# Recurrent layer over a gated scan: x handed over transposed, tanh in halves, half of the convolution on TensorE, 17 unrolled blocks

## What was changed

The kernel is new in nearly all its parts. x is laid out transposed before the launch, once plain (`xp`, channels by step and sequence) and once as `x4`, where four groups of 32 partitions hold the same 32 channels at four successive delays; the output leaves transposed and is turned back afterwards. A TensorE matmul with a 128 x 32 matrix of four stacked diagonals then sums four taps of 32 channels, so two such groups (`GROUPS`) do 8 taps in blocks 4 to 16 and 16, 12 or 8 in the first four; VectorE does the rest, and ScalarE and GpSimd none. Every matmul has 32 output channels (apart from those of the warm-up). `step` has 16 columns, not 48, and its tanh is two instructions of 128 x 16, one for each half of the channels, with a semaphore each. `y @ Wo` goes into the residual `x1` first, and layer 1's input is `Wx` times `x1` (before, `Wox` times `yT` was added to `Wx` times `xT`). The bias b is put into PSUM by ScalarE. GpSimd adds h to the residual. There are two blocks of 8 steps and 15 of 16, unrolled, and tables say after which step each piece of later work is issued.

```diff
-                n = 3 if s else 2
-                for m in range(HALVES):
-                    for k in range(HALVES):
-                        for j in range(4):
-                            rows = slice(j * QUARTER, (j + 1) * QUARTER)
-                            first = m * P + j * QUARTER
-                            last = nc.tensor.matmul(copies(c, m, s, n)[rows, :, :], Wh_sb[:, k, first:first + QUARTER],
-                                                    h[k].unsqueeze(1).broadcast_to([P, n, B]),
-                                                    start=False, stop=k == 1, skip_group_check=True)
-                last.then_inc(mm_ready, 1)
...
+LENGTHS = [8, 8] + [16] * 15
+STARTS = [sum(LENGTHS[:n]) for n in range(len(LENGTHS))]
...
+GROUPS = [2, 4, 4, 3] + [2] * (BLOCKS - 4)
+EARLY = 5
...
+AT_Z = {2: (0, 1, 2), 3: (12, 13, 14), 4: (25, 26, 27)}
+AT_OUTPUT = {1: (2, 3), 2: (13, 13), 3: (25, 25), 4: (38, 38)}
...
+def at_conv(n):
+    return AT_CONV.get(n, tuple(STARTS[n] - 64 + i for i in (6, 7, 9, 11, 13, 14, 15, 16)))
...
+            def load_pair(v):
+                first = STARTS[EARLY + 2 * v] * B - SLOT_HALO
+                if v >= SLOTS:
+                    for k in range(2):
+                        sp.wait_ge(conv_summed[k], EARLY + 2 * (v - SLOTS) + 2)
+                sp.dma_start(slots4[:, v % SLOTS, :, :], x4[:, :, first:first + SLOT_COLS]).then_inc(slot_in[v % SLOTS], 16)
...
+            load_early(0)
...
+            for n in range(BLOCKS):
+                v = n // 2
+                if n % 2 == 0 and 1 <= v < PAIRS:
+                    sp.wait_ge(h_ready[0], STARTS[n])
+                    load_pair(v)
+                    load_x(EARLY + 2 * v)
+                    load_x(EARLY + 2 * v + 1)
...
+            def add_h(n, c):
+                for m in range(2):
+                    pool.wait_ge(h_ready[m], STARTS[n] + (c + PIECE) // B)
+                acc = x1[:, n % RING, :, c:c + PIECE]
+                pool.tensor_tensor(acc, acc, h[:, n % RING, :, c:c + PIECE], ALU.add).then_inc(out_ready, 1)
...
+            def step(n, s, m):
+                g = STARTS[n] + s
+                act.wait_ge(mm_ready[m], 1 + g + 1 if m == 0 else g + 1)
+                if s == 0 and m == 0 and n >= RING:
+                    act.wait_ge(out_ready, parts_before(n - RING + 1))
+                cols = slice(s * B, (s + 1) * B)
+                nc.scalar.activation(h[:, n % RING, m, cols], rec_ps[n % 2][m][:, cols], ACT.Tanh).then_inc(h_ready[m], 1)
...
+            def conv_piece(n, i):
+                half, c, g = conv_pieces(n)[i]
+                if half == i == 0:
+                    if n < EARLY:
+                        pe.wait_ge(early_in[n], 16)
+                    else:
+                        pe.wait_ge(slot_in[pair_of(n) % SLOTS], 16 * (pair_of(n) // SLOTS + 1))
+                    pe.wait_ge(diag_ready, 1 if n == 0 else 2)
+                if c == g == 0:
+                    if 1 <= n <= 3:
+                        pe.wait_ge(conv_ready[half], n)
+                    elif n > 3:
+                        pe.wait_ge(conv_read[half], n - 3)
+                lo = max(c, 4 * B * g - STARTS[n] * B)
+                width = c + PIECE - lo
+                if width > 0:
+                    for q in range(TILES):
+                        hc = half * TILES + q
+                        last = nc.tensor.matmul(conv_ps[half][q * Q:(q + 1) * Q, lo:lo + width], diag[:, g, hc, :],
+                                                shifted(n, hc, lo - 4 * B * g, width), start=g == 0,
+                                                stop=g == GROUPS[n] - 1, skip_group_check=True)
+                if g == GROUPS[n] - 1 and c + PIECE == LENGTHS[n] * B:
+                    last.then_inc(conv_summed[half], 1)
...
+            def project(n, f, k):
+                if f == k == 0 and n > 0:
+                    pe.wait_ge(tanh_ready, n)
+                    pe.wait_ge(tail_step, TAIL * (n - 1) + TAIL - 1)
+                if f == 0:
+                    pe.wait_ge(conv_ready[k], n + 1)
+                w = LENGTHS[n] * BH
+                for c in range(TILES):
+                    at = f * N + c % 2 * Q
+                    src = by_batch(conv[:, n % CONV_RING, k, 0:LENGTHS[n] * B])[:, c // 2 * BH:(c // 2 + 1) * BH, :]
+                    nc.tensor.matmul(z_ps[c * Q:(c + 1) * Q, f * P:f * P + w].rearrange("p (b t) -> p b t", b=BH),
...
+            def outputs(n, m):
                 if m == 0:
+                    pe.wait_ge(y_ready, n + 1)
+                    if n == 0:
+                        pe.wait_ge(Wo_in, 32)
+                        pe.wait_ge(Wo_zeroed, 2)
+                        pe.wait_ge(bp_ready, 1)
+                    else:
+                        pe.wait_ge(x1_ready, 2 * n)
+                w = LENGTHS[n] * BH
+                to = x1_ps[:, m * 16 * B:m * 16 * B + LENGTHS[n] * B].rearrange("p (t b) -> p t b", b=B)
+                src = y[:, n % 2, 0:w].rearrange("p (b t) -> p t b", b=BH)
+                for j in range(2):
+                    for c in range(TILES):
+                        at = m * P + c * Q
+                        last = nc.tensor.matmul(to[c * Q:(c + 1) * Q, :, j * BH:(j + 1) * BH], Wo_sb[:, j, at:at + Q], src,
+                                                start=True, stop=True, skip_group_check=True)
+                if m == 1:
+                    last.then_inc(output_ready, 1)
...
+            def drive(n, i):
+                c, m, k = drive_pieces(n)[i]
+                if i == 0:
+                    pe.wait_ge(prefilled, 2 * (n + 1))
+                if c == m == 0:
+                    pe.wait_ge(x1_ready, 2 * n + k + 1)
+                for q in range(TILES):
+                    at = m * P + q * Q
+                    nc.tensor.matmul(rec_ps[n % 2][m][q * Q:(q + 1) * Q, c:c + PIECE], Wx_sb[:, k, at:at + Q],
+                                     x1[:, n % RING, k, c:c + PIECE], start=False, stop=False, skip_group_check=True)
...
+            def step(n, s):
+                g = STARTS[n] + s
+                if g == 0:
+                    before = [params[:, V_TAPS + k * TAPS:V_TAPS + (k + 1) * TAPS] for k in range(2)]
+                else:
+                    last_n = n if s else n - 1
+                    col = (s if s else LENGTHS[n - 1]) * B - B
+                    before = [h[:, last_n % RING, k, col:col + B] for k in range(2)]
+                for m in range(2):
+                    for k in range(2):
+                        if m == 0 and g > 0:
+                            pe.wait_ge(h_ready[k], g)
+                        for q in range(TILES):
+                            at = m * P + q * Q
+                            last = nc.tensor.matmul(rec_ps[n % 2][m][q * Q:(q + 1) * Q, s * B:(s + 1) * B],
+                                                    Wh_sb[:, k, at:at + Q], before[k], start=False, stop=k == 1,
+                                                    skip_group_check=True)
+                    last.then_inc(mm_ready[m], 1)
...
+            def tap(n, i):
+                s, half = vector_taps(n)[i]
+                first, last = s == 4 * GROUPS[n], s == TAPS - 1
+                acc = conv[:, n % CONV_RING, half, :]
+                if i == 0:
+                    for a in range(1 if n == 3 else n, n + 1):
+                        dve.wait_ge(x_in[a], 16)
+                    dve.wait_ge(z_ready, n - CONV_RING + 1)
+                if first:
+                    dve.wait_ge(conv_summed[half], n + 1)
+                    so_far = conv_ps[half][:, 0:16 * B]
+                else:
+                    link = s - 4 * GROUPS[n]
+                    if link == 1:
+                        dve.wait_ge(conv_read[half], n - 2)
+                    else:
+                        dve.wait_ge(conv_step[half], sum(TAPS - 4 * GROUPS[a] - 2 for a in range(3, n)) + link - 1)
+                    so_far = acc
+                c = cols_of(n)
+                ins = nc.vector.scalar_tensor_tensor(out=acc, in0=x_sb[:, half, c.start - s * B:c.stop - s * B],
+                                                     scalar=params[:, V_TAPS + half * TAPS + TAPS - 1 - s:V_TAPS + half * TAPS + TAPS - s],
+                                                     in1=so_far, op0=ALU.mult, op1=ALU.add)
+                ins.then_inc(conv_read[half] if first else conv_ready[half] if last else conv_step[half], 1)
+            evacuate(0)
...
+    xp = np.zeros((D, PITCH), f32)
+    xp[:, 0:T * B] = np.asarray(x).transpose(2, 1, 0).reshape(D, T * B)
...
+    x4 = np.zeros((P, 2 * TILES, PITCH), f32)
+    for q in range(4):
+        late = (3 - q) * B
+        x4[q * Q:(q + 1) * Q, :, late:T * B] = xp[:, 0:T * B - late].reshape(2 * TILES, Q, -1).transpose(1, 0, 2)
```

More of the change, by code:

```diff
@@ L60, in build @@
[L60 to L83, removed]
+P = 128
@@ L91, in sem @@
             return ctx.enter_context(nc.semaphore(name))
[L93 to L115, removed]
```

(106 more changed lines are left out.)

987 lines of the change are left out of this document (364 added, 623 removed).

## The computation

```python
# layer 0, conv_w = cond_1024[:, None, :], K = 16
conv = conv_b + sum((x_pad[:, k:k + L, :] * conv_w[k, 0] for k in range(K)))
proj = conv @ Wp + bp
B_t = jax.nn.softplus(proj[..., :N])
C_t = jnp.tanh(proj[..., N:])
u = x @ Ws + bs
decay = 1.0 + softplus(dt_log) * -softplus(A_log)      # dt = softplus(dt_log)
state = decay * state + dt * b_t * u_t                 # for each of 256 steps
y = c_t * state
x = x + y @ Wo + bo
# layer 1, h0 = cond_1024
xW = x @ Wx + b
h_next = jnp.tanh(h_prev @ Wh + xw_t)                  # for each of 256 steps
x = x + hs
```

## The kernel as it stood

| what | value |
|---|---|
| time, median of 3 | 327.97 us |
| profiled execution: time, span | 325.64 us, 323.7 us |
| first and last matmul of `step` begin | 30.6 us, 318.6 us |
| TensorE matmul busy | 292.1 us (90%) |
| VectorE, ScalarE, GpSimd busy | 235.4, 224.1, 164.4 us |
| chain that ended last | PE 66%, ACT 16%, issue 8%, DVE 4% |
| mean granted clock of TensorE | 0.977 |
| DMA, highest slice | 183 GB/s |

### One profiled run, no edit

One profiled execution on the slowest core, in us unless ns is written; L12 is line 12 of the kernel. 1 busy time (PEld: TensorE's weight loads), 2 busy tenths in 40 slices (PEclk: granted clock), 3 DMA queues, 4 the chain that ended last, 5 costly groups with the idle time before them and its releaser, 6 DMA issues.

```text
span 323.7 us, 20964 instructions
## 1 busy us (share of the span) xinstructions
PE 292.1 (90%) x8867; PEld 199.3 (62%) x8867; DVE 235.4 (73%) x475; ACT 224.1 (69%) x747; POOL 164.4 (51%) x218
## 2 busy tenths in 40 slices
PE   1987999999999996999999996999999999999873
PEld 1664556667675764757575764757676666767652
DVE  2949888897979883697988886588888889742201
ACT  3485686969697884978788784778878797725220
POOL 7064664565656763566665754566575657400000
PEclk9997799999999997999999998999999999999999
DMA  4520000212020210202021120211112011000101
GB/s 131 183 78 2 3 5 20 69 36 72 20 86 21 66 42 20 73 21 85 20 60 44 38 71 6 76 30 54 51 26 78 23 37 31 9 23 17 26 17 51
DMA packets 14542, 14.75 MB, mean 46 GB/s; under 512 B 1313, under 2 KB 14450, under 8 KB 14450
## 3 DMA queue, kind: packets, MB, share of 16 engines
q1 hardware_dynamic: 9904, 9.19, 9.2%
q10 hardware_dynamic: 4354, 4.20, 4.7%
q0 software_dynamic: 192, 0.00, 0.0%
HBM read 9.20 MB, written 4.19 MB: 41 GB/s over the span
## 4 chain that ended last, share of the span: by engine, by line
PE 66%; ACT 16%; issue 8%; DVE 4%; ACTq 3%; DMA 2%; SPq 1%; POOL 0%; POOLq 0%; DVEq 0%
PE psum L644 31%; PE psum L603 6%; PE psum L581 6%; PE psum L573 6%; PE psum L596 5%; PE psum L609 5%; PE psum L547 3%; ACTq L362 3%; ACT hT L500 3%; ACT z_relu L434 3%; ACT c_tanh L444 2%; ACT u_sb L439 2%; ACT products L400 2%; DMA x_rows<-in_x 2%; ACT xT L368 1%
## 5 line engine op out<-in xcount | busy, mean ns | idle before, releaser
L315 POOL TENSOR_TENSOR pool_conv<-pool_conv,products 128x256 f32<-128x256 f32 x200 | 158.1, 791 | 114.2 <-ACT products L400 87.7
L644 PEld LDWEIGHTS psum<-hT,Wh_sb 128*32 128x32 f32 x8192 | 106.4, 111 | 87.9 <-ACT hT L500 74.8
L644 PE MATMUL psum<-hT,Wh_sb 128*32 128x48 f32 (+1 forms) x8192 | 141.1, 210 | 16.3 <-ACT hT L500 9.1
L792 DVE SCALAR_TENSOR_TENSOR conv<-xT,columns,conv 128x256 f32<-128x256 f32 x208 | 125.1, 606 | 3.3
L500 ACT ACTIVATE hT<-psum 128x32 f32<-128x32 f32 x256 | 49.7, 194 | 80.5 <-PE psum L644 76.4
L400 ACT ACTIVATE products<-xT,columns 128x256 f32<-128x256 f32 x200 | 98.6, 502 | 1.8 <-POOL pool_conv L315 0.3
L596 PE MATMUL psum<-xT,Wx_sb 128*128 128x256 f32 (+2 forms) x184 | 51.1, 363 | 0.0
L842 DVE TENSOR_TENSOR out_rows<-psum,x_again 128x256 f32<-128x256 f32 x32 | 13.4, 419 | 38.1 <-PE psum L616 38.1
L609 PE MATMUL psum<-Wo_bo,yT 65*128 65x216 f32 (+2 forms) x126 | 33.2, 347 | 0.0
L596 PEld LDWEIGHTS psum<-xT,Wx_sb 128*128 128x128 f32 x184 | 27.8, 189 | 4.4
L806 DVE SCALAR_TENSOR_TENSOR drive<-z_squares,drive 128x128 f32<-128x128 f32 x48 | 27.8, 579 | 2.8 <-ACT z_squares L429 2.0
(11 more groups left out here) (66 smaller groups left out, 182.2 us busy)
## 6 DMA issues: line engine op xcount, KB each, us to landing
x_rows<-in_x SPq DMA_DIRECT2D x32, 128.0 KB
x_again<-in_x SPq DMA_DIRECT2D x32, 128.0 KB
out_dram<-out_rows ACTq DMA_DIRECT2D x32, 128.0 KB
Wh_sb<-in_Wh SPq DMA_DIRECT2D x1, 256.0 KB, 5.2
Wx_sb<-in_Wx SPq DMA_DIRECT2D x1, 256.0 KB, 4.8
Wp_sb<-in_Wp SPq DMA_DIRECT2D x1, 128.0 KB, 4.6
Ws_sb<-in_Ws SPq DMA_DIRECT2D x1, 64.0 KB, 4.9
Wo_bo<-in_Wo SPq DMA_DIRECT2D x1, 64.0 KB, 4.6
```

The costliest lines, as they stand in the source:

```text
L315: ins = pool.tensor_tensor(acc, acc, products[:, product_slot(c, h, k), :], ALU.add)
L644: last = nc.tensor.matmul(copies(c, m, s, n)[rows, :, :], Wh_sb[:, k, first:first + QUARTER], h[k].unsqueeze(1).broadcast_to([P, n, B]), s ...
L792: ins = nc.vector.scalar_tensor_tensor(out=acc, in0=src, scalar=weight, in1=so_far, op0=ALU.mult, op1=ALU.add)
```

## Expected

The prediction took the 256-step recurrence as the bound, with chain and TensorE issue both 0.76 us a step, set at 0.85: 25 + 256 x 0.85 + 5 = 248 us of span, plus 2 to 4, gives 250 us, range 230 to 285.

## Timing with the edit

Slower: a run takes 14.5% more time than it did.

The kernel after takes 374.13 us, the median of 4 runs (373.16 to 375.43), beside 326.42 us for the kernel before on the same chip: a ratio of 1.145 with a 95% interval of 1.135 to 1.156. It is slower, and far from the 250 us that were forecast. The span of the profiled execution is 373.6 us; the first and the last record of the steps begin at 25.9 and 370.0 us, so that a step takes 1.35 us in the mean.

What follows compares the result with a forecast made beforehand.

Steps and rivals of the forecast that it cites:

- the chain of tanh and matmuls: In each step: tanh 0.21, gap 0.07, 24 matmuls at 13 ns, about 0.17 us to the last end: 0.76 us.
- the issue of weight loads with the other work between: TensorE per block of 16 steps: 16 x 0.41 us for steps plus 5.5 us of pieces, 12.1 us, 0.76 a step.
- a weight load at 13 ns: In the steps: 106.4 us for 8,192 weight loads, 13 ns each, sets the issue, so 16 columns go no faster than 48.
- Four tiles of 32 in place of one of 128: Work between steps: eight records of 128 columns in four tiles take 0.21 us if the tiles run side by side.
- The pieces: Between steps: 26 pieces a block of 16 steps (8 conv, 6 z, 4 output, 8 drive), 5.5 us.
- The rival, the clock: TensorE stays at its lower clock level with fewer columns a step: 24 us a block, 410 us; slower given 0.06.
- VectorE: Per block: 16 taps at 0.47 us and about 4 us more, 11.5 us in a block of 13.6 us.
- The start: Before step 0: some 3.4 MB of loads, 20 us, then output, residual and drive: 25 us against 30.6.
- the end: After the last step: stays at 5 us.

Runs made afterwards that it cites:

- the best version: Kernel after with 256-column pieces, operands in storage order, drive and output matmuls of 128 channels, projections of 64, 48-column steps, bulk loads in eight parts: 311.99 us, 0.953.

## Afterwards

### Why the prediction was wrong

**The main cause is the number of TensorE instructions.** They arrive in blocks of 256, and the kernel after has 23,568 records of weight loads and matmuls, the one before 17,734. The packets that bring the blocks start at least 3.24 us apart, and 3.68 us in the median. Where TensorE used up a block sooner (in 2.3 us in the stretch that was counted) it then stood still: for 93.2 us in all it waited for nothing that the profile shows, against 6.6 us before, and of the 70 longer ones after the first 30 us 68 ended 1.2 to 1.6 us after an instruction packet had landed. Three runs show that this is the cause and not a companion. With half as many matmuls for the same columns in the convolution and in the drive (x1 times Wx), 21,552 records, TensorE was as busy as before (267.4 us against 267.2), the stops fell to 59.0 us, and the kernel took 349.7 us beside 332.4 for the kernel before, a ratio of 1.052 in place of 1.145. The other two take execution away and keep the number of instructions. With 48 columns in each step the kernel took 379.8 us; with 16 columns besides, in place of 128, in the drive and in large parts of the convolution and the projections (part of the sums is left out) TensorE was busy for 21 us less, and it still took 376.9 us. And with the projections and the output reading their operand in storage order, added to the kernel of 349.7 us, TensorE was busy for 25 us less, the stops grew by 28 us, and the kernel took 352.0 us.

**The step that failed.** The forecast took two limits for a step, the chain of tanh and matmuls (0.76 us) and the issue of weight loads with the other work between (0.76 us), and set 0.85 us a step. The chain was right: steps 0.69 us apart, with a piece of the convolution between, stand in the trace. The issue was not. The forecast priced a weight load at 13 ns, its matmul included, which is the pace in a burst of 32, and it had no term for the arrival of instructions. Over a block of 256 the pace is 3.46 us / 256, 13.5 ns a record (from the end of one stop to the end of the next), and weight loads and matmuls are records of their own, so a load with its matmul takes 27 ns. A step has 64 records, 0.87 us, before any other work. With the other work it is some 90, which is 1.2 us, and the steps came 1.35 us apart; the long stops, and stretches where a block executes for longer than it takes to arrive, are in the difference, which no run divides. Over the 344 us of the steps a block took 3.9 us in the mean. Four tiles of 32 in place of one of 128 were taken as free, since they stream side by side; they quadruple the instructions. The kernel before was at 4.2 us for 256 records, not far above the limit, and had no such stop every 256 records that could have shown it.

**The pieces.** Work between the steps goes in pieces; 16 records of a projection or of the output were put at 0.43 us. They took 0.9 to 1.1 us, because they read every 16th element of the moving operand: 398 ns a record against 285 for the drive. With the operand read in storage order the records fell to 326 ns (projection) and 292 (output), but the time did not (352.0 against 349.7 us). It was an error of the sum, hidden behind the stops.

**The rival, the clock.** The forecast's way to slower was TensorE at its lower level, 410 us. The side was right, and not for the reason given: the mean clock was 0.909, and with 48 columns in each step and a clock of 0.956 the kernel took 379.8 us, no less. Yet the worry was sound: the kernel before, with its spare columns taken out, fell to a clock of 0.756 and from 330.0 to 367.5 us. That a slower clock is paid for out of the stops in the kernel after is argued and not shown.

**VectorE** took 0.51 us a tap where the forecast had 0.47, and once the steps had begun TensorE waited for it for only 0.6 us. The start (25.9 us against 25) and the end (3.6 against 5) were about right.

**What stays open.** Without its stops the kernel would take 281 us by subtraction, 31 us above the forecast; the strided pieces and a clock of 0.909 are there to explain it, and no run divides it. No run got to 281 either: beyond the pieces of 256 columns each way to fewer instructions cost execution, and the best version still takes 312.0 us with 21.3 us of stops. Whether a block could arrive sooner in a program laid out otherwise was not tried. The length of single stops depends on other DMA traffic: with the 2.3 MB loads of that best version cut into eight parts the longest fell from 4.0 to 1.6 us, and the time by 9 us.

### What to carry to other kernels

Count the matmuls and weight loads per unit of time before splitting matmuls into tiles: where more than 256 records are to pass in some 3.5 us, look for fewer and longer matmuls first, and weigh what they cost in execution (pieces of 256 columns cost none here, tiles of 64 and 128 cost 35 us of busy time). If TensorE waits for "issue" in the middle of a group, count the records between two stops. Keep bulk loads in small parts, since a stop lasts longer while one is under way (4.0 against 1.6 us here). Keep spare columns where steps are narrow, until a run without them shows the same clock.

### What the runs showed of the hardware

- Instructions of TensorE come as 16 KB packets of a DMA queue, one for 256 records (92 packets for 23,568). In the kernel after they start at least 3.24 us apart, 3.68 us in the median, and the engine goes on 1.2 to 1.6 us after one has landed (68 of 70 stops). With a bulk load in flight (387 GB/s) a stop grew to 4.6 us.
- The granted clock does not follow TensorE's busy share alone: at a busy share of 95% it was 0.99 with 48 columns in each matmul of a step and 0.71 with 16.
- Four column tiles of 32 overlap their weight loads, 32 in 0.41 us. Loads of 64 take 0.55 us for 16, and tiles of 64 and 32 mixed in a step take 0.94 us for 24 loads.
- A moving operand with a stride of 16 elements costs 398 to 401 ns a record of 128 columns; rows of eight neighbours cost 326 ns and 128 neighbours 292, both with the stride of 16 in the PSUM result in its place.
